# Two of sixteen row maxima per round from half sums and half differences of the key halves

## The chip, the cores and the metric

The kernel runs on one core of a Trainium2 chip. The metric is the device time of one execution in microseconds; the number of a kernel is the median of several runs. Engines are named by their function: TensorE (PE in the rows, its weight loads PEld), VectorE (DVE), ScalarE (ACT), GpSimd (POOL), SyncE (SP, which issues most transfers).

## The reference

A block of attention with a linear memory read, then a feed-forward block, each followed by a layer norm. For this change the softmax of the attention matters:

```python
x: (2, 1024, 256); N_QUERY = 4; N_HEAD = 8; D_HEAD = 8
q = x @ Wq.T;  k = x @ Wk.T;  v = x @ Wv.T
scores = einsum('bsqhd,bthd->bqhst', qh, kh) / sqrt(D_HEAD)
a_dot = einsum('bqhst,bthd->bsqhd', softmax(scores), vh)
a_mem = elu(q) @ memory / (elu(q) @ memory_norm)
x = layernorm(x + (1 - w) * a_dot + w * a_mem)
x = layernorm(x + ffn(x))      # ternary weights, silu gate
```

There are 2 x 4 x 8 = 64 score matrices of 1024 queries by 1024 keys.

## The kernel before, in words

*Tiling.* The attention runs in 32 rounds (`quad(i, c)`, q = 4 i + c): 8 values of i (half of the queries, query group) by 4 of c (batch, half of the heads). A round has 512 queries, 4 heads and 1024 keys. Queries and keys lie in `qop` and `kop` as sums of low-precision pieces, which brings the contraction of 8 to 48 rows (`MAX_ROW`). The first 512 keys lie in partitions 0 to 47 and the second 512 in partitions 64 to 111; the queries are stored twice, in the same partitions. So a score matmul fills the upper or the lower half of the array's rows.

*Two kinds of scores.* The softmax subtracts a row maximum. The maxima of a round are taken ahead of it, from scores with the queries on the partitions: 16 *pairs* p = 4 x head + query tile, each two matmuls of 512 keys (`max_scores`, L1001, one per key half) into two PSUM banks, and one reduction over the 1024 columns on VectorE (`take_max`, L681). Pairs use banks 0 and 1 or 2 and 3 in turn, so pair p waits until pair p - 2 is reduced. The 16 columns of maxima are split into three bf16 pieces on GpSimd (`split_max`, L398), transposed on TensorE (`turn_max`, L1013), copied (L699) and moved by a transfer into three more rows of `qop`. Those rows meet constants in the rows behind the keys in `kop` (`ONE_PAIR`, set on GpSimd at L376), which subtracts the maximum inside the score matmul.

The scores of the round itself have the keys on the partitions: 32 matmuls t of 128 keys by 512 queries (`scores`, L1035), each into one of three PSUM banks in turn, so score t waits for exponential t - 3. ScalarE takes the exponential (L560) into `prob`. TensorE multiplies with V (`times_v`, L1047: 4 instructions, recorded as 8), two blocks behind, and adds up in one bank, which ScalarE copies once a round (`save_acc`, L549).

*The order of a round.* A round is written out as 8 blocks of 4 scores. In block tb TensorE issues: score 4 tb, a pair, scores 4 tb + 1 and 4 tb + 2, a second pair, score 4 tb + 3, and then the products with V of block tb - 2. The pairs run ahead: blocks 0 to 3 of round q take pairs 8 to 15 of round q + 1, blocks 4 to 7 take pairs 0 to 7 of round q + 2. In the last two rounds these run out. Between scores and products, block 4 also holds the transposes of the accumulator of the round before (L1068) and of the maxima. ScalarE takes the 32 exponentials in order, with the copy of the accumulator behind exponential 8, so in block 2. VectorE takes the reductions in order, and in block 4 to 5 the copy of the maxima and the division of the round before (L706, L708). Each engine works through its own queue in the written order, and semaphores join them.

*Before and after the rounds.* A first stage projects the inputs chunk by chunk and takes the first 24 pairs between that work (`early_scores`, `early_max`). The feed-forward block follows the last round.

## Time and profile before

| | before |
|---|---|
| median of 3 runs (lowest, highest) | 867.53 us (866.89, 868.16) |
| the profiled execution | 868.3 us |
| its span, first to last instruction | 866.5 us |
| TensorE busy | 795.6 us (92%) |
| VectorE busy | 761.0 us (88%), of it reductions L681 603.7 |
| ScalarE busy | 624.6 us (72%), of it exponentials L560 532.5 |
| GpSimd busy | 155.6 us (18%) |

The rounds fill the time from about 112 to 747 us, and the granted clock of TensorE is at its full level in nearly all of it (mean 0.96 over the span). Busy time is the union of the records of an engine; TensorE and VectorE records overlap their neighbours, so a busy engine isn't one at its limit. In the rows, a start, a duration and a count stand together where neighbours of one kind are merged; the square bracket gives the idle time before an instruction and what ended it.

### The profile page before, as it was taken

The page shows a single profiled execution, that of the slowest core. Times are in us where ns is not written, and L with a number is a line of the kernel's source. Part 1 is how long each engine was busy: PE and PEld are TensorE (multiplying, and loading weights), DVE is VectorE, ACT ScalarE, POOL GpSimd, SP SyncE. Part 2 cuts the span into 40 slices and gives each one's busy share as a digit, 9 for nine tenths or more (in the row PEclk, how much of TensorE's full clock was granted, in tenths as well). Part 3 has the DMA queues.
Part 4 walks back from the last instruction along what each step waited for, and adds up shares of the span by engine and source line. Part 5 has one row for each costly group of instructions (what it writes and reads, how often), then busy time and mean ns, then how long its engine had stood idle before and what let it go on. Part 6 is the DMA issues. An engine that isn't in the chain of part 4 may idle for free.

```text
span 866.5 us, 14132 instructions
## 1 busy us (share of the span) xinstructions
PE 795.6 (92%) x5068; PEld 248.9 (29%) x5068; DVE 761.0 (88%) x910; ACT 624.6 (72%) x1189; POOL 155.6 (18%) x231
## 2 busy tenths in 40 slices
PE   6548899999999999999999999999999999889886
PEld 3323422222222222222222222222222222235554
DVE  2557789999999999999999999999999997777777
ACT  3503468888888888888888888888888887754432
POOL 5311244430000000000000000000000340144443
PEclk9757769999999999999999999999999999999999
DMA  5423320111000000000000000000000000000001
GB/s 165 119 87 83 91 84 20 69 29 63 25 23 26 22 20 20 20 21 21 20 20 23 24 24 25 24 20 20 20 22 20 20 3 2 2 0 1 26 25 49
DMA packets 16877, 30.42 MB, mean 35 GB/s; under 512 B 4456, under 2 KB 12520, under 8 KB 16104
## 3 DMA queue, kind: packets, MB, share of 16 engines
q1 hardware_dynamic: 15688, 23.24, 8.2%
q10 hardware_dynamic: 1120, 6.29, 2.2%
q8 instruction: 40, 0.66, 0.3%
q14 instruction: 29, 0.24, 0.1%
HBM read 22.97 MB, written 5.77 MB: 33 GB/s over the span
## 4 chain that ended last, share of the span: by engine, by line
PE 75%; DVE 8%; ACT 6%; issue 5%; DMA 3%; SPq 1%; POOL 0%; ACTq 0%; POOLq 0%; DVEq 0%
PE ps L1047 29%; PE ps L1035 23%; PE ps L1001 10%; ACT prob L560 3%; PE ps L1149 3%; PE ps L1164 2%; PE ps L1068 2%; PE ps L974 2%; ACT acc_sb L549 2%; DVE mx L681 2%; DMA k_pieces<-pck 1%; DVE rest L805 1%; DVE rest L801 1%; DMA kop<-k_pieces 1%; DVE kop L761 1%
## 5 line engine op out<-in xcount | busy, mean ns | idle before, releaser
L681 DVE TENSOR_REDUCE mx<-ps 128x1 f32<-128x1024 f32 x512 | 603.7, 1220 | 33.4 <-PE ps L1001 27.2
L560 ACT ACTIVATE prob<-ps 128x512 f32<-128x512 f32 x1024 | 532.5, 605 | 107.7 <-PE ps L1035 107.5
L1035 PE MATMUL ps<-qop,kop 51*128 51x512 bf16 x1024 | 315.5, 386 | 8.8 <-ACT prob L560 5.2
L1047 PE MATMUL ps<-prob,vop 128*32 128x512 f32 x2048 | 273.4, 607 | 3.0
L1001 PE MATMUL ps<-kop,qop 48*128 48x512 f16 x1024 | 263.3, 393 | 13.5 <-DMA kop<-k_pieces 12.1
L1035 PEld LDWEIGHTS ps<-qop,kop 51*128 51x128 f16 x1024 | 77.9, 94 | 354.3 <-ACT prob L560 288.5
L398 POOL TENSOR_TENSOR mpc<-mx,zeros 128x16 bf16<-128x16 f32 x32 | 7.0, 220 | 535.0 <-DVE mx L681 535.0
L1001 PEld LDWEIGHTS ps<-kop,qop 48*128 48x128 bf16 x1024 | 51.6, 94 | 88.0 <-DVE mx L681 67.3
L1047 PEld LDWEIGHTS ps<-prob,vop 128*32 128x32 f32 x2048 | 40.7, 108 | 61.1 <-issue 42.8
L1149 PE MATMUL ps<-qop,upT 128*128 128x512 f16 x128 | 48.6, 379 | 9.4 <-DVE rest L801 9.3
L1149 PE MATMUL ps<-qop,upT_fine 128*128 128x512 f16 x128 | 48.5, 379 | 0.0
L455 POOL TENSOR_TENSOR prob<-rest,coarse 128x512 f16<-128x512 f32 x32 | 33.7, 1052 | 38.2 <-DVE rest L805 38.2
L587 ACT ACTIVATE elu_e<-ps,wscale 128x512 f32<-128x512 f32 x32 | 22.0, 687 | 21.5 <-PE ps L1149 21.5
L805 DVE TENSOR_TENSOR rest<-rest,prob 128x512 f32<-128x512 f32 x32 | 29.4, 920 | 0.0
L974 PE MATMUL ps<-prob,WT 128*128 128x512 f32 (+1 forms) x48 | 28.4, 731 | 0.7 <-ACT prob L486 0.7
L801 DVE SCALAR_TENSOR_TENSOR rest<-ps,hscale,elu_e 128x512 f32<-128x512 f32 x32 | 23.8, 744 | 5.1 <-PE ps L1149 3.1
L937 PE MATMUL ps<-memd,sig 128*128 128x130 f32 x64 | 17.4, 435 | 11.8 <-DVE sig L671 6.0
L579 ACT ACTIVATE prob<-rest 128x512 f16<-128x512 f32 x32 | 20.0, 623 | 11.4 <-DVE rest L801 11.4
L486 ACT ACTIVATE prob<-ps 128x512 f32<-128x512 f32 x8 | 4.6, 592 | 30.1 <-PE ps L950 30.1
L1068 PE MATMUL ps<-identf,acc_sb 112*128 112x112 f32 x128 | 19.2, 272 | 3.0
L1164 PE MATMUL ps<-kop,prob 128*128 128x256 bf16 x192 | 21.4, 273 | 0.0
L1149 PEld LDWEIGHTS ps<-qop,upT 128*128 128x128 bf16 x128 | 12.5, 98 | 27.7 <-DVE rest L801 8.2
(107 smaller groups left out, 430.6 us busy)
## 6 DMA issues: line engine op xcount, KB each, us to landing
qop<-q_pieces SPq DMA_DIRECT2D x64, 192.0 KB
q_pieces<-pcs SPq DMA_DIRECT2D x16, 192.0 KB, 3.3
fraw<-in_L_ffn_W_up ACTq DMA_DIRECT2D x2, 1024.0 KB, 7.9
xr<-in_L_attn_x SPq DMA_DIRECT2D x4, 512.0 KB, 7.4
fraw<-in_L_ffn_W_gate ACTq DMA_DIRECT2D x2, 1024.0 KB, 5.0
fraw<-in_L_ffn_W_down ACTq DMA_DIRECT2D x2, 1024.0 KB, 7.5
kop<-k_pieces SPq DMA_DIRECT2D x8, 192.0 KB
out<-kop SPq DMA_DIRECT2D x3, 512.0 KB, 2.9
```

The costliest lines, as they stand in the source:

```text
L455: pool.tensor_tensor(hp[:, g % 2, 1, rr, :], hid[n % 3][:, :], coarse[:, :].broadcast_to([P, HALF]), ALU.mult).then_inc(hlo_done, 1)
L560: nc.scalar.activation(prob[:, t % PSLOTS, :], ps[:, 4 + slot_of(t) % 3, :], ACT.Exp, scale=SCALE).then_inc(prob_done, 1)
L681: v.tensor_reduce(mx[:, c % 2, p:p + 1], ps[:, 2 * (p % 2):2 * (p % 2) + 2, :], AX.XY, ALU.max, negate=True).then_inc(max_done, 1)
L801: v.scalar_tensor_tensor(out=hid[n % 3][:, :], in0=ps[:, 2 + n % 2, :], scalar=hscale[:, 2:3], in1=silu[n % 2][:, :], op0=ALU.mult, op1=AL ...
L805: v.tensor_tensor(hid[(n - 1) % 3][:, :], hid[(n - 1) % 3][:, :], hp[:, (n - 1) // ER % 2, 0, (n - 1) % ER, :], ALU.subtract).then_inc(hre ...
L974: last = pe.matmul(ps[0:np_, proj_bank(ch, j), :], WT[:, kc, P * j:P * j + np_], xT[:, kc, ch % 2, :], start=(kc == 0), stop=(kc == KC - 1))
L1001: last = pe.matmul(ps[:, 2 * (p % 2) + half, :], qop[rows, c, j, P * st:P * (st + 1)], kop[rows, b, HG * hg + j, :], start=True, stop=True)
L1035: pe.matmul(ps[:, 4 + slot_of(t) % 3, :], kop[rows, b, HG * hg + j, key:key + P], qop[rows, c, j, :], start=True, stop=True).then_inc(scor ...
L1047: pe.matmul(ps[VW * j:VW * (j + 1), ACC, :], vop[:, b, key_tile(t), HG * hg + j, :], prob[:, t % PSLOTS, :], start=(group == 0), stop=(gro ...
L1068: last = pe.transpose(ps[:, MISC, SEL0 + SELW * st:SEL0 + SELW * (st + 1)], acc_sb[0:SELW, c % 2, P * st:P * (st + 1)], identf[0:SELW, 0:S ...
L1149: last = pe.matmul(ps[:, 2 * w + r % 2, :], wt[:, w, kc, P * r:P * (r + 1)], zp[:, g % 2, e, kc, :], start=(kc == 0 and e == 0), stop=(kc ...
L1164: last = pe.matmul(ps[:, DOWN_BANKS[st // 2], DM * (st % 2):DM * (st % 2 + 1)], hp[:, g % 2, e, r, P * st:P * (st + 1)], wt[:, r, :], star ...
```

## The change

For two scores a and b, max(a, b) = (a + b)/2 + |a - b|/2. The change uses this for two of the 16 pairs of each round from round 1 on: pairs 13 and 15, the second and fourth query tile of the fourth head. For that head the halves of sum and difference of the two key halves are prepared once per batch in a new tensor `ksd`: the rows of the first key half times 1/2, and those of the second times 1/2 or -1/2, so that one matmul over 112 rows gives 512 half sums or 512 half differences. An aided pair is then two such matmuls (half difference first), an absolute value of the half differences on ScalarE from PSUM into SBUF (`fold_difference`, in ScalarE's queue behind exponentials 9 and 13), and one instruction on VectorE that adds it to the half sums in PSUM and takes the maximum over 512 columns.

The rest follows from it. The add-max gives the maximum with a positive sign, so the fourth head's constants in `kop` are negative and its other two reductions leave out the negation. The rows of `qop` between 48 and 63 are cleared on GpSimd at the start, as they now meet the zero rows of `ksd`, and the first load of `qop` waits for that. VectorE makes the signs from the identity at the start (`fold_signs`, four small instructions) and scales the keys, for batch 0 between the early reductions 11 and 12 and for batch 1 at the end of round 0 (`fold_keys`, two instructions each).

```diff
--- before.py
+++ after.py
+OPS = 6
+AIDED_HEAD = HG - 1
+AIDED = tuple(TPC * AIDED_HEAD + st for st in (1, 3))
+LOWEST = -3.0e38
+MINUS_ONE_PAIR = -(1.0 + 0x00BC00 / 2 ** 23) * 2.0 ** -7
...
+        ksd = sb("ksd", [GROUP + MAX_ROW, BATCH, 2, NH // HG, HALF], FP16)
+        fold = sb("fold", [P, 4])
+        adif = sb("adif", [P, 2, HALF])
+        both = sb("both", [P, HALF])
...
                 b, hg = c // 2, c % 2
                 src = qd[b, i].rearrange("a (d h) s -> (a d) (h s)", d=DH)[:, HG * HALF * hg:HG * HALF * (hg + 1)]
+                if is_first(i, c):
+                    sp.wait_ge(qop_clear, 1)
                 for half in range(2):
...
                 pool.memset(vop[:, b, :, :, DH:DH + 1], 1.0).then_inc(ops_set, 1)
                 pool.memset(vop[:, b, :, :, DH + 1:VW], 0.0).then_inc(ops_set, 1)
-                pool.wait_ge(ops_set, 4 * b + 2)
+                pool.wait_ge(ops_set, OPS * b + 2)
                 for half in range(2):
-                    pool.memset(kop[GROUP * half + 32:GROUP * (half + 1), b, :, :].rearrange("r h s -> r (h s)").bitcast(F32),
-                                ONE_PAIR).then_inc(ops_set, 1)
-                pool.wait_ge(ops_set, 4 * (b + 1))
+                    tail = kop[GROUP * half + 32:GROUP * (half + 1), b, :, :].rearrange("r (g j) s -> r g j s", g=NH // HG).bitcast(F32)
+                    pool.memset(tail[:, :, 0:AIDED_HEAD, :], ONE_PAIR).then_inc(ops_set, 1)
+                    if half == 0:
+                        pool.wait_ge(ops_set, OPS * b + 3)
+                    else:
+                        pool.wait_ge(ops_set, OPS * b + 5)
+                    pool.memset(tail[:, :, AIDED_HEAD, :], MINUS_ONE_PAIR).then_inc(ops_set, 1)
+                pool.wait_ge(ops_set, OPS * (b + 1))
             pool.wait_ge(const_ready, CONSTS)
+            pool.memset(qop[32:GROUP, :, :, :].rearrange("r c h s -> r (c h s)").bitcast(F32), 0.0).then_inc(qop_clear, 1)
+            pool.wait_ge(qop_clear, 1)
             set_operands(0)
...
                     nc.scalar.activation(zp[:, g % 2, 0, kc, :], ps[:, zbank(g, kc), :], ACT.Copy).then_inc(zhi_done, 1)
+            def fold_difference(q, p):
+                n = aided_nth(q, p)
+                act.wait_ge(dif_ready, n + 1)
+                if n >= 2:
+                    act.wait_ge(max_done, pair_of_aided(n - 2) + 1)
+                nc.scalar.activation(adif[:, n % 2, :], ps[:, 2 * (p % 2) + 1, :], ACT.Abs).then_inc(adif_done, 1)
             def save_acc(i, c):
...
                     nc.scalar.activation(prob[:, t % PSLOTS, :], ps[:, 4 + slot_of(t) % 3, :], ACT.Exp,
                                          scale=SCALE).then_inc(prob_done, 1)
+                    for p in AIDED:
+                        if exists(i, c, 1) and t == 2 * (p - PAIRS // 2) - 1:
+                            fold_difference(q + 1, p)
                     if t == 2 * HG and not first:
...
                     if p == 0 and not (isinstance(i, int) and q < 2):
                         dve.wait_ge(split_step, 4 * (q - 1))
-                    v.tensor_reduce(mx[:, c % 2, p:p + 1], ps[:, 2 * (p % 2):2 * (p % 2) + 2, :],
-                                    AX.XY, ALU.max, negate=True).then_inc(max_done, 1)
+                    if is_aided(q, p):
+                        n = aided_nth(q, p)
+                        dve.wait_ge(adif_done, n + 1)
+                        v.tensor_tensor_reduce(both[:, :], ps[:, 2 * (p % 2), :], adif[:, n % 2, :], 1.0, LOWEST,
+                                               ALU.add, ALU.max, mx[:, c % 2, p:p + 1]).then_inc(max_done, 1)
+                    else:
+                        v.tensor_reduce(mx[:, c % 2, p:p + 1], ps[:, 2 * (p % 2):2 * (p % 2) + 2, :],
+                                        AX.XY, ALU.max, negate=p // TPC != AIDED_HEAD).then_inc(max_done, 1)
...
                     take_max(*at(i, c, 2), range(split, PAIRS // 2))
+                if is_first(i, c):
+                    fold_keys(1)
                 if is_last(i) and c == 2:
...
+            def fold_signs():
+                dve.wait_ge(ident_ready, 2)
+                v.tensor_reduce(fold[:, 2:3], identf[:, 0:MAX_ROW], AX.X, ALU.add).then_inc(fold_ready, 1)
+                v.tensor_reduce(fold[:, 3:4], identf[:, GROUP:P], AX.X, ALU.add).then_inc(fold_ready, 1)
+                dve.wait_ge(fold_ready, 2)
+                v.tensor_scalar(fold[:, 0:1], fold[:, 2:3], fold[:, 3:4], 0.5, ALU.add, ALU.mult).then_inc(fold_ready, 1)
+                v.tensor_scalar(fold[:, 1:2], fold[:, 2:3], fold[:, 3:4], 0.5, ALU.subtract, ALU.mult).then_inc(fold_ready, 1)
+            def fold_keys(b):
+                dve.wait_ge(kop_in[b], 64)
+                dve.wait_ge(fold_ready, 4)
+                for k in range(2):
+                    v.tensor_scalar(ksd[:, b, k, :, :], kop[0:GROUP + MAX_ROW, b, AIDED_HEAD:NH:HG, :],
+                                    fold[0:GROUP + MAX_ROW, k:k + 1], None, ALU.mult).then_inc(ksd_done, 1)
+            fold_signs()
             scale_keys(0)
...
                 take_rest(2, j)
             early_max(11)
+            fold_keys(0)
             early_max(12)
...
                     if not (is_first(i, c) and p < 2):
                         pe.wait_ge(max_done, PAIRS * q + p - 1)
+                    if is_aided(q, p):
+                        if q < 4:
+                            pe.wait_ge(ksd_done, 2 * (b + 1))
+                        for k, ready in ((1, dif_ready), (0, score_a)):
+                            pe.matmul(ps[:, 2 * (p % 2) + k, :], qop[0:GROUP + MAX_ROW, c, j, P * st:P * (st + 1)],
+                                      ksd[:, b, k, hg, :], start=True, stop=True).then_inc(ready, 1)
+                        continue
                     for half in range(2):
```

Left out are the new semaphores, the counting helpers `aided_nth`, `pair_of_aided` and `is_aided` (q > 0 and p in `AIDED`), and two more places where 4 becomes `OPS`.

## Rows read from the trace of the kernel before

**Rows 1.** Busy us of PE, PEld, DVE, ACT, POOL; granted clock, DMA share, GB/s:

```profile
400.00:500.00 100.00, 98.63 (x665) 23.91 (x664) 96.89 (x96) 84.79 (x166) 4.38 (x20) 1.00 0.06 22
```

**Rows 2.** Timeline of VectorE (start, duration, instruction, out<-in, count): three reductions:

```profile
409.90 1.23 DVE L681 TENSOR_REDUCE mx<-ps 128x1 f32<-128x1024 f32 x1
...
411.04 1.22 DVE L681 TENSOR_REDUCE mx<-ps 128x1 f32<-128x1024 f32 x1
...
412.29 1.23 DVE L681 TENSOR_REDUCE mx<-ps 128x1 f32<-128x1024 f32 x1
```

**Rows 3.** Timeline of TensorE and ScalarE, an ordinary block with two pairs:

```profile
411.64 0.39 PE L1035 MATMUL ps<-qop,kop 51*128 51x512 bf16 x1
...
412.06 2.06 ACT L560 ACTIVATE prob<-ps 128x512 f32<-128x512 f32 x4 [0.33 <-PE ps L1035]
...
412.71 0.39 PE L1035 MATMUL ps<-qop,kop 51*128 51x512 bf16 x1
...
413.03 1.06 PE L1047 MATMUL ps<-prob,vop 128*32 128x512 f32 x8
...
414.03 0.39 PE L1035 MATMUL ps<-qop,kop 51*128 51x512 bf16 x1
```

**Rows 4.** Timeline of TensorE, a block of the last rounds, without pairs:

```profile
728.36 0.60 PE L1035 MATMUL ps<-qop,kop 51*128 51x512 bf16 x3
...
729.43 0.39 PE L1035 MATMUL ps<-qop,kop 51*128 51x512 bf16 x1 [0.47 <-ACT prob L560]
...
730.75 0.39 PE L1035 MATMUL ps<-qop,kop 51*128 51x512 bf16 x2
```

**Rows 5.** Timeline of GpSimd, the first step of two splits:

```profile
404.47 0.22 POOL L398 TENSOR_TENSOR mpc<-mx,zeros 128x16 bf16<-128x16 f32 x1 [18.94 <-DVE mx L681]
...
424.51 0.22 POOL L398 TENSOR_TENSOR mpc<-mx,zeros 128x16 bf16<-128x16 f32 x1 [18.94 <-DVE mx L681]
```

**Rows 6.** Groups by line and shape, VectorE: busy, mean ns | idle before:

```profile
L792 DVE TENSOR_TENSOR fraw<-ps,qop 128x512 f32<-128x512 f32 x8 | 5.1, 685 | 0.7 <-ACT qop L541 0.6
...
L744 DVE TENSOR_SCALAR upT_fine<-upT 128x1024 bf16<-128x1024 bf16 x4 | 1.7, 427 | 0.1
```

**Rows 7.** Timeline of ScalarE in block 2, from the copy to exponential 12:

```profile
399.67 0.59 ACT L549 ACTIVATE acc_sb<-ps 128x512 f32<-128x512 f32 x1
...
400.63 0.62 ACT L560 ACTIVATE prob<-ps 128x512 f32<-128x512 f32 x1
...
401.10 0.63 ACT L560 ACTIVATE prob<-ps 128x512 f32<-128x512 f32 x1
...
401.74 0.60 ACT L560 ACTIVATE prob<-ps 128x512 f32<-128x512 f32 x1
```

**Rows 8.** Timeline of TensorE in block 3, scores 14 and 15:

```profile
401.79 0.39 PE L1035 MATMUL ps<-qop,kop 51*128 51x512 bf16 x1
...
402.39 0.39 PE L1035 MATMUL ps<-qop,kop 51*128 51x512 bf16 x1
```

**Rows 9.** Timeline of TensorE at changes between half-height and full-height work:

```profile
731.82 0.39 PE L1035 MATMUL ps<-qop,kop 51*128 51x512 bf16 x1 [0.47 <-ACT prob L560]
...
732.14 0.23 PE L1107 MATMUL ps<-identb,tern 128*128 128x128 bf16 x1
...
74.17 0.59 PE L974 MATMUL ps<-prob,WT 128*128 128x512 f32 x1
...
74.59 0.59 PE L974 MATMUL ps<-prob,WT 128*128 128x512 f32 x1
...
75.12 0.39 PE L1001 MATMUL ps<-kop,qop 48*128 48x512 f16 x2
```

**Rows 10.** Timeline of GpSimd and VectorE near the start:

```profile
9.22 3.65 POOL L376 MEMSET kop<- 32x2048 f32 x2
...
22.59 1.16 POOL L411 TENSOR_TENSOR pcs<-rest,pcs 128x512 bf16<-128x512 f32 x1 [9.72 <-ACT pcs L517]
...
10.43 2.29 DVE L608 TENSOR_REDUCE bound<-xr 128x1 f32<-128x2048 f32 x1 [2.42 <-DMA xr<-in_L_attn_x]
```

More of the change, by code:

```diff
@@ L186, in times_v_done, with aided_nth, pair_of_aided, is_aided @@
             return TILES * q + 2 * HG * (t // (2 * HG)) + HG * (t % 2) + head_of(t) + 1
+        def aided_nth(q, p):
+            return len(AIDED) * (q - 1) + AIDED.index(p)
+        def pair_of_aided(n):
+            return PAIRS * (1 + n // len(AIDED)) + AIDED[n % len(AIDED)]
+        def is_aided(q, p):
+            return q > 0 and p in AIDED
         def rows_of(half, n):
@@ L213, in attention_ffn_kernel @@
         score_a, max_done = sem("score_a"), sem("max_done")
+        fold_ready, ksd_done, qop_clear = sem("fold_ready"), sem("ksd_done"), sem("qop_clear")
+        dif_ready, adif_done = sem("dif_ready"), sem("adif_done")
         split_step, mt_ready, mt_copied = sem("split_step"), sem("mt_ready"), sem("mt_copied")
@@ L302, in load_kop @@
                 sp.wait_ge(pc_out[2], 16 * (2 * b + hs + 1))
-                sp.wait_ge(ops_set, 4 * (b + 1))
+                sp.wait_ge(ops_set, OPS * (b + 1))
                 for r in range(KPIECES):
@@ L1027, in scores @@
                     if isinstance(i, int) and i == 0 and c % 2 == 0:
-                        pe.wait_ge(ops_set, 4 * (b + 1))
+                        pe.wait_ge(ops_set, OPS * (b + 1))
                     pe.wait_ge(mrow_in[c], 32 * (i + 1))
```

## The prediction

> **What bounds the kernel now.** I read the busy table by stretches first. In a stretch of whole rounds VectorE is busy 96.89 of 100 us and ScalarE 84.79 [rows 1]. That invites the reading that VectorE, which takes the 16 maxima of a round, sets the time. The second view, VectorE's own timeline, speaks against it. The second reduction of a block starts 1.14 us after the first (409.90 to 411.04), but the next block's first one only 1.25 us after that [rows 2]. So two reductions need 2 x 1.14 = 2.28 us of a block, and about 0.11 us goes into waiting for scores, which a busy share hides because the records overlap.
>
> The third view, the timelines of TensorE and ScalarE, gives what does set the 2.39 us of a block [rows 3]. The first score starts at 411.64, its exponential at 412.06, 0.42 later. The block's last score starts at 412.71, 0.65 after that exponential, whose PSUM bank it takes over (three banks serve the scores in turn). The products with V follow at 413.03 (0.32), and the next block's first score at 414.03 (1.00). The sum 0.42 + 0.65 + 0.32 + 1.00 = 2.39 is the whole block, and no maximum is in it [rows 3]. The fourth view tests this: near the end two rounds have blocks without maxima. There the first scores start at 728.36 and 730.75, again 2.39 us apart, with the last score at 729.43 [rows 4]. All VectorE work on scores is gone, and the block isn't shorter. A round takes 20.04 us, from one split of the maxima on GpSimd (404.47) to the next (424.51) [rows 5]: six such blocks and two longer ones, as block 2 also copies the accumulator and block 4 also transposes.
>
> **The change, part by part.** *VectorE.* Two reductions of 1024 columns become two add-max instructions over 512. The nearest row with the same operands, one half in PSUM and one in SBUF, takes 0.685 us [rows 6]; the far end is the removed reduction at 1.22 us [rows 2]. I take 0.7. That frees about 0.45 us per aided pair, but on an engine that isn't in the chain: worth nothing.
>
> *ScalarE.* Each aided pair adds one absolute value of 128x512 from PSUM to SBUF. The accumulator copy has that shape; it starts at 399.67 and takes 0.59 us [rows 7]. Exponentials that don't wait start 0.48 apart (400.63, 401.10) [rows 7], so I charge 0.48. Behind it on ScalarE are the exponentials, for which scores wait. Copies, exponentials and absolute values follow each other in the kernel before too, without a table load between them, so I charge none.
>
> Now the place. The first absolute value (pair 13) stands behind exponential 9, in block 2, which is the block with the copy, and the second (pair 15) behind exponential 13 in block 3. I work this through in the times of one round:
> - Exponentials 10 and 11 start at 400.63 and 401.10 without a wait, and exponential 12 at 401.74 [rows 7]. The absolute value takes the place of 10. Its operand is there by then, as TensorE issues it ahead of block 2's last score. So 10 goes to 401.10, 11 to 401.58, and 12 to 402.06, 0.32 late.
> - Score 14 waits for exponential 11: it started at 401.79 [rows 8], 0.69 after it, and now starts at 402.27 (0.48 late).
> - Behind score 14 TensorE has pair 15, then score 15. Before, two scores could stream side by side, as each fills one half of the array's rows: of three scores at 728.36 the first two start together, and all three take 0.60 where one takes 0.39, so the third starts 0.21 later [rows 4]. The half sums and half differences use 112 rows, so each has the array to itself, 0.21 us.
> - A change between half-height and full-height work also costs. After a half-height score the first full-height transpose starts 0.32 later (731.82, 732.14), 0.11 over 0.21. The other way, the projection's passes start 0.42 to 0.43 apart (74.17, 74.59), and the scores behind them 0.53 later (75.12), 0.10 over [rows 9]. I charge 0.10 each way. These are other operations than the new ones; the ends are 0 and 0.20.
> - So score 15 starts at 402.27 + 0.21 + 0.10 + 0.21 + 0.21 + 0.10 = 403.10, instead of 402.39 [rows 8]: 0.71 late. By exponential 12 alone it could go at 402.06 + 0.65 = 402.71.
> - Its products with V follow 0.32 later and block 4's first score 1.00 after them [rows 3]: at 404.42 instead of 403.71, 0.71 late too. ScalarE's second absolute value is hidden by then: after exponentials 12 and 13, itself, 14 and 15 it is free at 402.06 + 5 x 0.48 = 404.46, and exponential 16 can't start before 404.42 + 0.42 = 404.84.
>
> Block 2 itself doesn't grow. Its last score moves by the two or three tenths that pair 13's full-height matmuls take longer, while its products wait for the copy anyway, which ends at 399.67 + 0.59 = 400.26 [rows 7]; what is left over vanishes behind exponential 12. If that cover were gone it would cost about 0.2 more.
>
> The new waits: the add-max of pair 13 waits for its absolute value until about 400.63 + 0.62 = 401.25 and ends near 402.0. Pair 15's matmuls need that bank, but not before 402.58, so even an add-max of 1.22 would just hide. Behind the waiting instruction VectorE has the reduction of pair 14, which waits for its own scores in any case, as the first of a block does [rows 2]. The absolute value of pair 15 starts at 402.06 + 2 x 0.48 = 403.02, so its add-max ends at about 404.4, near where the split started before (404.47, [rows 5]); TensorE's transpose of the split, itself 0.71 later, covers the rest.
>
> Later blocks have no slack to win this back: each is the same chain [rows 3]. So a round grows by 0.71, and 31 rounds hold aided pairs: 31 x 0.71 = 22.0 us.
>
> *Once per run.* Four scalings of key halves, 1024 half-precision columns each. The nearest row, 1024 16-bit columns in SBUF, takes 0.427 [rows 6]; one column per step as in the reduction would be 1.22. Two of them stand between early reductions, where the chain runs through VectorE: 0.85. The other two stand at the end of round 0, where VectorE's 0.11 per block takes part of them: 0.5. GpSimd clears query rows, as many columns as two memsets that took 3.65 together, and then idles 9.72 before its next work at 22.59 [rows 10]: hidden, else 3.65. SyncE's first load of query rows, which now waits for the clearing, needs GpSimd's work of 22.59 first. VectorE's four tiny sign instructions fit into the 2.42 it idles before the first bound [rows 10], else under 1.
>
> The sum is 22.0 + 0.85 + 0.5 = 23.4 us. On the profiled execution (span 866.5, 868.3 with what lies around it) that gives 891.7; on the median of 867.5, which is 0.8 lower, 890.9.
>
> **The rivals.**
> - *VectorE sets the blocks.* Then the removed work comes off: 62 pairs x 0.45 = 28 us, less 1.4 for the scalings: 841. Its place is blocks 2 and 3, and it decides from the point at which two reductions take longer than the score chain. They need 2.28 against 2.39 [rows 2, 3], and blocks without them aren't shorter [rows 4]. The share of 96.89 speaks for it [rows 1]. The Trainium skill, Perfetto Trace Analysis, section Identifying the Most-Contended Engine, says that the engine with the highest occupancy is to be optimised first; it takes occupancy as fair for VectorE and sets matmul busy time aside. By that rule this rival's time would come out. Here the trace disagrees: 2.39 us a block with and without its work. Chance 0.05.
> - *No cost for changing height.* The two 0.10 go: 0.51 x 31 + 1.4 = 17.2, so 884.8. For it: between half-height scores no such gap shows [rows 4]. Against it stand both changes seen [rows 9]. Chance 0.20.
> - *Only ScalarE's queue counts.* The full-height matmuls find gaps, and score 15 goes when exponential 12 lets it: 0.32 x 31 + 1.4 = 11.3, so 878.8. Chance 0.10.
> - *Everything hides.* ScalarE has four exponentials in 2.06 of 2.39 us [rows 3]. If the idle 0.33 of several blocks could be used, only the scalings stay: 868.9. Against it: three score banks don't let ScalarE run ahead. Chance 0.05.
> - *Changes of height cost double.* Two more 0.10: 0.91 x 31 = 28.2, and up to 3 for longer scalings: 898.7. Chance 0.12.
> - *The change doesn't do what it says:* the add-max takes as long as the reduction. By the working above the time stays at the forecast, and this is inside its chance.
>
> **How the numbers follow.** The forecast, 891, has 0.48; with the rivals that is 1.00. The range 879 to 898 leaves out the first and the fourth rival (0.10), about half of the third and a part of the fifth: 0.19 in all. Two tenths of a per cent is about what a measurement of this kernel can tell from no change. Faster: the first rival, 0.05. Same: the fourth, 0.05. Slower: the rest, 0.90.
>
> **What would show it.** Rounds, from one split on GpSimd to the next, grow from 20.04 to about 20.75 us, all of it between the scores of blocks 2 and 4; other blocks keep 2.39. On TensorE score 14 waits for ScalarE, half difference and half sum start 0.21 apart, and score 15 follows 0.3 behind. VectorE is busy less, and idles more. The forecast is wrong if other blocks shrink below 2.39, if score 15 still follows exponential 12 by 0.65, or if the absolute values wait for TensorE or bring a table load with them.

## The result, and the profile after

The changed kernel takes 894.08 us (median of 5 runs, 893.11 to 895.45), the kernel before 867.64 on the same chip (866.89 to 868.88). The ratio is 1.0305 (95% interval 1.0291 to 1.032): 26.4 us slower, where 23.4 were forecast. The profiled execution took 895.45 us, its span is 893.6.

The groups of the page answer to rows 2 and 6: busy us, mean ns of one, then idle time before them.

```profile
L730 DVE TENSOR_REDUCE mx<-ps 128x1 f32<-128x1024 f32 x450 | 533.5, 1220 | 46.6 <-PE ps L1078 41.7
L727 DVE CUSTOM_DVE_ANT_0 both<-ps,adif 128x512 f32<-128x512 f32 x62 | 42.9, 692 | 40.8 <-ACT adif L581 40.8
L581 ACT ACTIVATE adif<-ps 128x512 f32<-128x512 f32 x62 | 39.8, 642 | 0.3 <-PE ps L1073 0.2
```

The add-max does what the change says: 0.69 us against 1.22. The table of windows (columns as in [rows 1]) shows that VectorE's busy share falls from 96.89 to 89.66, and the time still rises:

```profile
400.00:500.00 100.00, 98.73 (x645) 23.80 (x644) 89.66 (x103) 85.66 (x169) 3.50 (x16) 1.00 0.06 22
```

GpSimd's timeline, the first step of two splits [rows 5]. The round grew from 20.04 to 20.80 us (forecast 20.75):

```profile
419.27 0.22 POOL L430 TENSOR_TENSOR mpc<-mx,zeros 128x16 bf16<-128x16 f32 x1 [19.68 <-DVE mx L727]
...
440.07 0.22 POOL L430 TENSOR_TENSOR mpc<-mx,zeros 128x16 bf16<-128x16 f32 x1 [19.69 <-DVE mx L727]
```

TensorE's timeline through blocks 2 and 3 (L1112 a score, L1073 a half difference or half sum), from the first score of block 2 to the first of block 4:

```profile
413.35 0.39 PE L1112 MATMUL ps<-qop,kop 51*128 51x512 bf16 x1
...
415.96 0.39 PE L1112 MATMUL ps<-qop,kop 51*128 51x512 bf16 x1
...
416.87 0.39 PE L1112 MATMUL ps<-qop,kop 51*128 51x512 bf16 x1
417.19 0.39 PE L1073 MATMUL ps<-ksd,qop 112*128 112x512 f16 x1
417.42 0.38 PE L1073 MATMUL ps<-ksd,qop 112*128 112x512 f16 x1
417.73 0.39 PE L1112 MATMUL ps<-qop,kop 51*128 51x512 bf16 x1
...
419.04 0.39 PE L1112 MATMUL ps<-qop,kop 51*128 51x512 bf16 x1
```

Before, the first scores of blocks 2 and 3 stand here on TensorE:

```profile
398.76 0.39 PE L1035 MATMUL ps<-qop,kop 51*128 51x512 bf16 x1
...
401.32 0.39 PE L1035 MATMUL ps<-qop,kop 51*128 51x512 bf16 x1
```

Block 2 takes 415.96 - 413.35 = 2.61, 0.05 more than before (2.56); block 3 takes 3.08 instead of 2.39. Inside block 3 the steps are those of the forecast: score 14 (416.87), half difference 0.32 later (0.31 forecast), half sum 0.23 later (0.21), score 15 0.31 later (0.31). Before, score 15 came 0.60 after score 14 [rows 8]; now it is 0.86.

ScalarE's timeline over the same stretch, from the copy to exponential 13:

```profile
414.27 0.59 ACT L589 ACTIVATE acc_sb<-ps 128x512 f32<-128x512 f32 x1
414.74 0.60 ACT L600 ACTIVATE prob<-ps 128x512 f32<-128x512 f32 x1
415.22 0.62 ACT L581 ACTIVATE adif<-ps 128x512 f32<-128x512 f32 x1
...
416.17 0.65 ACT L600 ACTIVATE prob<-ps 128x512 f32<-128x512 f32 x1
416.65 0.66 ACT L600 ACTIVATE prob<-ps 128x512 f32<-128x512 f32 x1
```

The absolute value (415.22) waits for nothing and takes one place of 0.48 in the queue. Exponential 11 starts at 416.17, and score 14, which takes over its bank, 0.70 later. Exponential 12 starts 3.30 after the start of block 2, where it was 2.98 before: 0.32 late, as forecast. Score 14 starts 3.52 after it instead of 3.03, 0.49 late (0.48 forecast). ScalarE has no idle time between exponential 8 (413.77) and these, so score 14 comes at that time whether block 2 takes 2.56 or 2.61. VectorE, below, idles where the 0.5 us per pair were saved (L727 is the add-max):

```profile
415.98 0.69 DVE L727 CUSTOM_DVE_ANT_0 both<-ps,adif 128x512 f32<-128x512 f32 x1 [0.76 <-ACT adif L581]
416.60 0.08 DVE L727 DVE_READ_ACCUMULATOR2_ANT mx<- 128x1 f32 x1
416.61 1.23 DVE L730 TENSOR_REDUCE mx<-ps 128x1 f32<-128x1024 f32 x1
418.43 0.69 DVE L727 CUSTOM_DVE_ANT_0 both<-ps,adif 128x512 f32<-128x512 f32 x1 [0.60 <-ACT adif L581]
```

What was not forecast is in one round alone, the one in which batch 1's keys are scaled. On GpSimd the splits of rounds 1 and 2 lie 26.07 us apart (before 123.74 to 143.80, 20.06):

```profile
122.85 0.22 POOL L430 TENSOR_TENSOR mpc<-mx,zeros 128x16 bf16<-128x16 f32 x1 [11.08 <-DVE mx L727]
...
129.38 5.45 POOL L455 TENSOR_SCALAR tern<-fraw,wscale 128x2048 bf16<-128x2048 f32 x1
...
148.92 0.22 POOL L430 TENSOR_TENSOR mpc<-mx,zeros 128x16 bf16<-128x16 f32 x1 [14.10 <-DVE mx L727]
```

On VectorE the two scalings (L894) take 2.54 us together, the first of them 2.15 while GpSimd's L455 runs. It ends at 135.11, 0.28 behind the end of L455 (134.83), and the second takes 0.47:

```profile
132.96 2.54 DVE L894 TENSOR_SCALAR ksd<-kop,fold 112x1024 f16<-112x1024 f16 x2
```

On TensorE the next pair waits for the reduction behind them, 1.48 us:

```profile
136.69 0.52 PE L1078 MATMUL ps<-kop,qop 48*128 48x512 f16 x2 [1.48 <-DVE mx L730]
```

And from there the granted clock is down. The round is 5.3 us longer than the later ones, so more is lost behind the wait than in it. The windows around it (the number third from the end is the clock):

```profile
128.00:132.00 4.00, 3.97 (x32) 0.90 (x27) 3.93 (x5) 3.60 (x8) 4.00 (x2) 1.00 0.01 1
132.00:136.00 4.00, 3.19 (x25) 0.65 (x17) 4.00 (x4) 3.19 (x7) 2.83 (x1) 1.00 0.10 39
136.00:140.00 4.00, 3.13 (x15) 0.45 (x15) 4.00 (x4) 1.68 (x3) 0.00 (x0) 0.60 0.13 53
140.00:144.00 4.00, 4.00 (x16) 0.72 (x16) 1.75 (x3) 2.71 (x6) 0.00 (x0) 0.50 0.02 6
144.00:148.00 4.00, 4.00 (x20) 0.66 (x16) 1.42 (x3) 2.08 (x5) 0.00 (x0) 0.62 0.00 0
148.00:152.00 4.00, 3.87 (x31) 1.10 (x25) 3.29 (x6) 2.98 (x6) 2.84 (x5) 1.00 0.01 2
```

Behind that wait the clock is at 0.50 to 0.62, so mostly at 1.2 GHz, from 136 to 148 us, and a window holds 15 to 20 matmuls. With the keys scaled earlier (below), the same three windows hold 24 to 30.

The whole difference of the two spans, 27.1 us, is then: -0.9 up to the split of round 1, +6.0 for the round behind it, 29 later rounds with +0.743 each (their mean), 21.5, and +0.4 at the end: 27.0.

### The profile page after: what moved, and what is told of

Same layout as the page of the kernel before. It is cut to its first block, busy times and chain, and to the rows that moved or that the text cites. A ratio compares the mean times of both kernels' runs of the same rounds, so it can differ in the third digit from the quotient of the medians.

```text
span 893.6 us, 14400 instructions
## 1 busy us (share of the span) xinstructions
PE 819.0 (92%) x5068; PEld 253.2 (28%) x5068; DVE 737.0 (82%) x980; ACT 652.3 (73%) x1251; POOL 159.5 (18%) x236
## 4 chain that ended last, share of the span: by engine, by line
PE 69%; ACT 12%; DVE 8%; issue 6%; DMA 3%; SPq 1%; POOL 0%; ACTq 0%; POOLq 0%; DVEq 0%
PE ps L1124 25%; PE ps L1112 21%; PE ps L1078 8%; ACT prob L600 7%; PE ps L1226 3%; PE ps L1241 2%; PE ps L1145 2%; PE ps L1073 2%; ACT adif L581 2%; PE ps L1044 2%; DVE mx L730 2%; DMA k_pieces<-pck 1%; DVE rest L856 1%; ACT acc_sb L589 1%; DVE rest L852 1%
## 5 line engine op out<-in xcount | busy, mean ns | idle before, releaser
L600 ACT ACTIVATE prob<-ps 128x512 f32<-128x512 f32 x1024 | 539.3, 613 | 107.1 <-PE ps L1112 106.8
L730 DVE TENSOR_REDUCE mx<-ps 128x1 f32<-128x1024 f32 x450 | 533.5, 1220 | 46.6 <-PE ps L1078 41.7
L1112 PE MATMUL ps<-qop,kop 51*128 51x512 bf16 x1024 | 324.6, 386 | 12.0 <-ACT prob L600 5.1
L1078 PE MATMUL ps<-kop,qop 48*128 48x512 f16 x900 | 236.8, 393 | 15.6 <-DMA kop<-k_pieces 12.2
L1112 PEld LDWEIGHTS ps<-qop,kop 51*128 51x128 f16 x1024 | 79.6, 94 | 376.7 <-ACT prob L600 310.9
L727 DVE CUSTOM_DVE_ANT_0 both<-ps,adif 128x512 f32<-128x512 f32 x62 | 42.9, 692 | 40.8 <-ACT adif L581 40.8
L1078 PEld LDWEIGHTS ps<-kop,qop 48*128 48x128 bf16 x900 | 47.8, 94 | 70.9 <-DVE mx L730 49.4
L581 ACT ACTIVATE adif<-ps 128x512 f32<-128x512 f32 x62 | 39.8, 642 | 0.3 <-PE ps L1073 0.2
L1073 PE MATMUL ps<-ksd,qop 112*128 112x512 f16 x124 | 38.5, 393 | 0.0
L630 ACT ACTIVATE elu_e<-ps,wscale 128x512 f32<-128x512 f32 x32 | 22.0, 687 | 21.5 <-PE ps L1226 21.5
L518 ACT ACTIVATE prob<-ps 128x512 f32<-128x512 f32 x8 | 4.6, 592 | 31.1 <-PE ps L1020 30.9
```

Of the source, the lines that this page charges most:

```text
L581: nc.scalar.activation(adif[:, n % 2, :], ps[:, 2 * (p % 2) + 1, :], ACT.Abs).then_inc(adif_done, 1)
L600: nc.scalar.activation(prob[:, t % PSLOTS, :], ps[:, 4 + slot_of(t) % 3, :], ACT.Exp, scale=SCALE).then_inc(prob_done, 1)
L727: v.tensor_tensor_reduce(both[:, :], ps[:, 2 * (p % 2), :], adif[:, n % 2, :], 1.0, LOWEST, ALU.add, ALU.max, mx[:, c % 2, p:p + 1]).then_ ...
L730: v.tensor_reduce(mx[:, c % 2, p:p + 1], ps[:, 2 * (p % 2):2 * (p % 2) + 2, :], AX.XY, ALU.max, negate=p // TPC != AIDED_HEAD).then_inc(ma ...
L1073: pe.matmul(ps[:, 2 * (p % 2) + k, :], qop[0:GROUP + MAX_ROW, c, j, P * st:P * (st + 1)], ksd[:, b, k, hg, :], start=True, stop=True).then ...
L1078: last = pe.matmul(ps[:, 2 * (p % 2) + half, :], qop[rows, c, j, P * st:P * (st + 1)], kop[rows, b, HG * hg + j, :], start=True, stop=True)
```

## The experiments

My theory was that the loop of score, exponential and products sets the round, so that work taken from VectorE is worth nothing, and that the added 0.74 is ScalarE's place in the queue plus the full-height matmuls. The main rival was that VectorE, at 97%, sets it.

**Half the reduction work, in the kernel before.** Every reduction reads 512 columns; the maxima of the second key half are left out.

```diff
-v.tensor_reduce(mx[:, c % 2, p:p + 1], ps[:, 2 * (p % 2):2 * (p % 2) + 2, :], AX.XY, ALU.max, negate=True)
+v.tensor_reduce(mx[:, c % 2, p:p + 1], ps[:, 2 * (p % 2), :], AX.X, ALU.max, negate=True)
```

> The kernel before, with every reduction over the first 512 of its 1024 columns (the second key half is left out of all maxima, so what is subtracted isn't the full maximum). This takes about 0.5 us from each of 16 reductions of a round, eight times what the change freed on VectorE. Theory (the chain first score, exponential, last score, products sets a block): blocks stay at 2.39 us, rounds at 20.05, the time at 867 within 0.3%. Rival (VectorE sets the blocks): rounds fall by more than 1 us until another engine binds, the time below 840.

Measured: 862.08 us, ratio 0.9938 (0.9918 to 0.9959). Its table of windows, and two steps of GpSimd's timeline:

```profile
400.00:500.00 100.00, 97.79 (x669) 24.36 (x665) 54.69 (x95) 85.05 (x165) 4.38 (x20) 1.00 0.06 22
```

```profile
396.93 0.22 POOL L398 TENSOR_TENSOR mpc<-mx,zeros 128x16 bf16<-128x16 f32 x1 [18.94 <-DVE mx L681]
...
416.98 0.22 POOL L398 TENSOR_TENSOR mpc<-mx,zeros 128x16 bf16<-128x16 f32 x1 [18.94 <-DVE mx L681]
```

VectorE's share fell from 96.89 to 54.69, and a round is 20.05 us, as before. So VectorE doesn't set the rounds. The time is 0.6% lower, where I expected at most 0.3%. The 5 us come from ahead of the steady rounds: the split of round 1 is at 116.83 instead of 123.74. Of these 6.9 us, 2.4 are gained by the split of round 0 (87.50 instead of 89.90), where early reductions are in the chain. The rest goes with a higher granted clock (0.94 instead of 0.55 from 105 to 110 us, 0.74 instead of 0.50 from 110 to 115); what raised it isn't shown.

**The absolute value alone, in the kernel before.** Two of 128x512 per round, from a tensor in SBUF, at the places that the change gives them; nothing reads them.

```diff
+            def fold_difference(q, p):
+                n = 2 * (q - 1) + AIDED.index(p)
+                nc.scalar.activation(adif[:, n % 2, :], rest[0][:, :], ACT.Abs).then_inc(adif_done, 1)
...
+                    for p in AIDED:
+                        if exists(i, c, 1) and t == 2 * (p - PAIRS // 2) - 1:
+                            fold_difference(q + 1, p)
```

> The kernel before, with only ScalarE's part added: two absolute values of 128x512 per round in the places of the change (behind exponentials 9 and 13), their operand a tile in SBUF that nobody waits for; maxima as before. Theory: the exponentials behind them come 0.32 us late at exponential 12, block 3 can't win that back, so rounds 20.05 + 0.32 = 20.37 and the time 867.6 + 31 x 0.32 = 877.5. Rival 1 (only the full-height matmuls cost): 867.6. Rival 2 (ScalarE's time counts in full, 2 x 0.48): 897.

Measured: 881.4 us, ratio 1.016 (1.0138 to 1.0182); rounds of 20.52 (GpSimd, 410.81 to 431.33), so +0.48 where 0.32 was expected. Block 3 takes 0.40 more, block 4 0.08. Of the 0.16 above the forecast, ScalarE's timeline shows 0.04: the exponential behind an absolute value from SBUF starts 0.52 after it, not 0.48, so exponential 12 is 0.36 late. Another 0.04 lies between it and score 15 (0.69 instead of 0.65). The 0.08 of block 4 are the second absolute value's: it delays exponential 15, and score 18 waits for that.

```profile
406.96 0.64 ACT L549 ACTIVATE adif<-rest 128x512 f32<-128x512 f32 x1
407.48 2.08 ACT L568 ACTIVATE prob<-ps 128x512 f32<-128x512 f32 x4
```

**The full-height matmuls alone, in the changed kernel.** No absolute value, and the aided pairs are reduced as the others are, over half sums and half differences, so their maxima aren't the reference's.

```diff
-                    for p in AIDED:
-                        if exists(i, c, 1) and t == 2 * (p - PAIRS // 2) - 1:
-                            fold_difference(q + 1, p)
...
-                        v.tensor_tensor_reduce(both[:, :], ps[:, 2 * (p % 2), :], adif[:, n % 2, :], 1.0, LOWEST, ...)
+                    v.tensor_reduce(mx[:, c % 2, p:p + 1], ps[:, 2 * (p % 2):2 * (p % 2) + 2, :],
+                                    AX.XY, ALU.max, negate=p // TPC != AIDED_HEAD)
```

> The changed kernel without its absolute values: the half differences and half sums are made by the full-height matmuls of 112 rows, but VectorE reduces both banks with the old reduction of 1024 columns (so the maxima of the aided pairs are left out). Theory: block 3's last score goes 0.32 + 0.22 + 0.31 = 0.85 behind score 14 instead of 0.60, 0.24 late, and block 2 grows by 0.05, so rounds take 20.05 + 0.29 = 20.34; with some 4 to 5 us once for the scaled keys 880 to 881. Rival (the cost is ScalarE's alone): rounds stay at 20.05, 872. Rival (full-height matmuls cost twice what I charge): rounds 20.6 or more, 888.

Measured: 881.95 us, ratio 1.0173 (1.0145 to 1.0201). Rounds of 20.31, so +0.26; blocks 2 and 3 both take 2.61, the others what they took. TensorE's timeline, from one score over both full-height matmuls (L1064) to the next score:

```profile
412.01 0.38 PE L1103 MATMUL ps<-qop,kop 51*128 51x512 bf16 x1
412.32 0.39 PE L1064 MATMUL ps<-ksd,qop 112*128 112x512 f16 x1
412.55 0.38 PE L1064 MATMUL ps<-ksd,qop 112*128 112x512 f16 x1
412.86 0.39 PE L1103 MATMUL ps<-qop,kop 51*128 51x512 bf16 x1
```

The steps are 0.31, 0.23 and 0.31: a change of height costs about 0.1 more than a stream of 0.21 to 0.23, each way. The two parts together, 0.48 + 0.26 = 0.74, are the 0.74 of the changed kernel. That they meet to the hundredth is in part luck: the absolute values from SBUF hold the queue longer, and their part lies in other blocks (0.40 in block 3 and 0.08 in block 4, while the changed kernel has nearly all of it in block 3 and 0.01 in block 4). This kernel also has the long round at the start (26.4), so that isn't the absolute value's doing.

**The keys of batch 1 scaled earlier, in the changed kernel:** in round 0 between the reductions of pairs 11 and 12, where GpSimd is idle, instead of at its end.

```diff
+                if is_first(i, c):
+                    take_max(*at(i, c, 1), range(PAIRS // 2, PAIRS - 4))
+                    fold_keys(1)
+                    take_max(*at(i, c, 1), range(PAIRS - 4, PAIRS))
...
-                if is_first(i, c):
-                    fold_keys(1)
```

> The changed kernel, with the two scalings of batch 1's keys moved in round 0 from its end to between VectorE's reductions of pairs 11 and 12, where GpSimd does nothing. Theory: in the changed kernel the first of them takes 2.15 us instead of 0.47 as GpSimd works beside it, TensorE runs dry behind it and its clock falls to half, so that round 1 takes 26.1 us, 5.3 more than the later ones. Moved, the pair costs under 1 us and round 1 takes 20.8 to 21.5, the time 889 to 890; rounds stay at 20.80. Rival (the clock falls in the first rounds in any case): 894.

Measured: 889.9 us, ratio 1.0272 (1.0247 to 1.0296). VectorE's and GpSimd's timelines:

```profile
116.55 0.87 DVE L896 TENSOR_SCALAR ksd<-kop,fold 112x1024 f16<-112x1024 f16 x2
```

```profile
122.86 0.22 POOL L430 TENSOR_TENSOR mpc<-mx,zeros 128x16 bf16<-128x16 f32 x1 [11.09 <-DVE mx L727]
...
143.15 0.22 POOL L430 TENSOR_TENSOR mpc<-mx,zeros 128x16 bf16<-128x16 f32 x1 [8.30 <-DVE mx L727]
```

The same two scalings take 0.87 instead of 2.54, the round 20.29 instead of 26.07, and the granted clock is 1.00 in every window from 128 to 152 us, here the window that was at 0.50 in the changed kernel:

```profile
140.00:144.00 4.00, 3.86 (x24) 0.87 (x21) 2.84 (x6) 3.80 (x9) 0.66 (x3) 1.00 0.03 12
```

The later rounds stay at 20.79. The place of the scalings thus costs 5.8 us in this stretch; the profiled spans differ by 5.7 (893.6 against 887.9), the medians by 4.2. That GpSimd's work beside a scaling holds it up fits both places, and a third: in the changed kernel the first scaling of batch 0 starts at 79.57 beside GpSimd's L443 (78.81 to 79.97), takes 0.67 and ends 0.27 behind it, as the one in round 0 ends 0.28 behind L455. A scaling at the old place without GpSimd's work wasn't tried.

**Aided pairs in blocks 0 and 1, in the changed kernel:** the third head's pairs 9 and 11, away from the copy.

```diff
-AIDED_HEAD = HG - 1
+AIDED_HEAD = HG - 2
...
-                    pool.memset(tail[:, :, 0:AIDED_HEAD, :], ONE_PAIR).then_inc(ops_set, 1)
+                    pool.memset(tail[:, :, :, :], ONE_PAIR).then_inc(ops_set, 1)
```

> The changed kernel with the third head aided instead of the fourth: pairs 9 and 11, so that the absolute values stand behind exponentials 1 and 5, in blocks 0 and 1, where no copy of the accumulator stands. Theory: four exponentials and one absolute value, 5 x 0.48 = 2.4 us, fit an ordinary block, so ScalarE costs nothing there, and only the full-height matmuls stay, 0.22 in each of two blocks: rounds 20.05 + 0.44 = 20.49 and the time 894.1 - 31 x 0.3 = 884.7. Rival (ScalarE's added work counts wherever it stands): rounds 20.8, 894.

Measured: 885.51 us, ratio 1.0217 (1.0195 to 1.024), rounds of 20.48 (GpSimd, 394.73 to 415.21). The place next to the copy thus costs 0.32 of the 0.76 between 20.04 and 20.80, as much as exponential 12 was late by the copy and an absolute value in one block. The rest remains.

**Does a shorter loop help more? Products ahead of the last score, in the kernel before.** The loop contains the last score and the products behind it, so I issued the products first.

```diff
-                    scores(i, c, HG * tb + 3)
...
                         times_v(*at(i, c, -1), TB - 2 + tb)
+                    scores(i, c, HG * tb + 3)
```

> The kernel before, with one move on TensorE: a block's last score is issued behind the products with V instead of ahead of them. Theory: the last score's wait for the first exponential (0.65) then no longer holds up the products; the chain of 2.39 is broken, and VectorE's two reductions (2 x 1.14 = 2.28 us) set the blocks, so rounds take 19.3 to 19.6 and the time is 843 to 853. Rival (TensorE's own work sets the 2.39): 867 within 0.5%. Rival (the late last score delays ScalarE's next exponentials): slower than 868.

Measured: 941.2 us, ratio 1.0838 (1.0809 to 1.0866). A miss: I had the sign wrong, and the last rival held. TensorE's timeline, one block:

```profile
405.10 0.39 PE L1035 MATMUL ps<-qop,kop 51*128 51x512 bf16 x2
...
406.18 0.39 PE L1035 MATMUL ps<-qop,kop 51*128 51x512 bf16 x1 [0.25 <-ACT prob L560]
...
406.71 1.07 PE L1047 MATMUL ps<-prob,vop 128*32 128x512 f32 x8
...
407.71 0.39 PE L1035 MATMUL ps<-qop,kop 51*128 51x512 bf16 x2
```

The block is 2.61 now. With three banks the last score, now behind the products, hands its late exponential on to the third score of the next block (406.18), which waits for it. The wait moved and grew, and was not removed.

**The products in two halves, in the kernel before.** Scores 0 and 1, a pair, the products of 256 queries, scores 2 and 3, a pair, the products of the other 256; the copy one exponential earlier. The streams over which ScalarE works are then spread evenly.

```diff
                     scores(i, c, HG * tb)
+                    scores(i, c, HG * tb + 1)
                     if exists(i, c, ahead):
                         max_scores(*at(i, c, ahead), [first])
-                    scores(i, c, HG * tb + 1)
+                    if tb > 1:
+                        times_v(i, c, tb - 2, (0,))
...
                     scores(i, c, HG * tb + 2)
+                    scores(i, c, HG * tb + 3)
...
-                        times_v(i, c, tb - 2)
+                        times_v(i, c, tb - 2, (1,))
```

> The kernel before with TensorE's order in a block rewritten: scores 0 and 1, the first pair, the products with V of queries 0 to 255, scores 2 and 3, the second pair, the products of queries 256 to 511; the accumulator is copied behind exponential 7 instead of 8. Theory: half of the products now lies in each wait for an exponential, so the chain of 2.39 us no longer holds; TensorE needs about 4 x 0.22 + 2 x 0.45 + 4 x 0.10 = 2.2 us per block, ScalarE 1.95, and VectorE's two reductions, 2.28, set the blocks: rounds 19.1 to 19.6, the time 838 to 853. Rival (more changes between half-height work and products cost more than the chain): 867 or slower.

Measured: 825.26 us, ratio 0.9517 (0.9489 to 0.9544), rounds of 18.78. It beats both kernels, by more than I expected, and a block of two halves takes 2.22, less than the 2.28 at which I thought VectorE would stop it. TensorE's timeline, one half block of 1.11 us, and the table of windows:

```profile
402.40 0.39 PE L1035 MATMUL ps<-qop,kop 51*128 51x512 bf16 x2
402.63 0.38 PE L1001 MATMUL ps<-kop,qop 48*128 48x512 f16 x2
402.94 0.64 PE L1049 MATMUL ps<-prob,vop 128*32 128x256 f32 x8
403.51 0.39 PE L1035 MATMUL ps<-qop,kop 51*128 51x512 bf16 x2
```

```profile
400.00:500.00 100.00, 98.33 (x1058) 26.26 (x1050) 99.83 (x101) 94.70 (x177) 5.29 (x24) 1.00 0.07 24
```

Two scores stream side by side, then two pair halves, then the products, with no wait between them: 0.23 + 0.31 + 0.57 = 1.11.

**Is VectorE the bound now, at 99.83%?** The same kernel with every reduction over 512 columns (second key half left out of the maxima, the edit of the first experiment).

> The order with split products, without aided pairs, and every reduction over the first 512 columns only (the second key half is left out of all maxima). In that order VectorE shows no idle time in a round of 18.79 us, but TensorE's half blocks of 1.11 us add up to the same 18.79 without a wait for it. Theory: TensorE sets the round there, VectorE is only just in time, so rounds stay within 18.7 to 18.8 and the time within 1% below 825 (the early reductions may give a few us). Rival (VectorE sets the round): rounds fall below 18.3, the time below 812.

Measured: 819.14 us, ratio 0.9443 (0.9422 to 0.9463), rounds of 18.74 (GpSimd, 396.49 to 415.23). The table of windows:

```profile
400.00:500.00 100.00, 98.32 (x1057) 25.80 (x1057) 62.02 (x102) 94.91 (x177) 4.37 (x20) 1.00 0.06 23
```

No. VectorE at 99.83 or at 62.02, the round is the same within 0.05. TensorE's queue sets it: 16 half blocks of 1.11 are 17.8 (not the whole round, as the expectation says), the transposes take 0.64 more, and the rest of 0.3 to 0.4 is a wait for the copy of the accumulator. But VectorE is full as well with split products: 16 reductions that start 1.135 apart and 0.62 for the copy of the maxima and the division are 18.78. The two limits nearly coincide there, so by this sum a quicker TensorE alone would have gained nothing more. Of the 8.1 us between the two profiled spans, 7.1 lie ahead of the split of round 1 again.

**The change on top of the split products,** with the keys scaled earlier: aided pairs 13 and 15, and then, in a second kernel, 9 and 11 with the absolute value behind the block's last exponential.

```diff
-                        if exists(i, c, 1) and t == 2 * (p - PAIRS // 2) - 1:
+                        if exists(i, c, 1) and t == 2 * (p - PAIRS // 2) + 1:
```

> The same order of TensorE with the two aided pairs (and the scalings of batch 1's keys early in round 0). Theory: where VectorE sets the blocks the change has something to win, but in the two aided blocks TensorE then needs 2.2 + 0.3 us, above VectorE's 2.28 in the others and 1.95 here, so it loses about 0.2 to 0.3 us per aided block against the run without aided pairs: 10 to 20 us slower than that run. Rival (VectorE's relief of 0.45 per pair comes off): 28 us faster than that run.

> The order with split products and two aided pairs in the cheapest places I know: pairs 9 and 11 (blocks 0 and 1, away from the copy), each absolute value behind the last exponential of its block, so that no exponential waits for the half differences. Theory: ScalarE then costs nothing, and the two full-height matmuls with the changes of height make two half blocks 1.43 us long instead of 1.11: rounds 18.79 + 0.64 = 19.43, the time 825.3 + 31 x 0.64 = 845. Rival (VectorE's relief of 0.9 a round comes off): rounds of 18, below 815. Rival (ScalarE's queue decides as in the run before with pairs 13 and 15): rounds of 20, above 860.

Measured: 872.58 us for the first, ratio 1.007 (1.0044 to 1.0096), and 853.5 for the second, 0.9827 (0.9801 to 0.9852); rounds of 20.29 and 19.71, where split products alone have 18.78. Both are worse than expected. ScalarE's timeline of the first: its absolute value waits for the half difference, and the exponentials queue behind it.

```profile
405.38 0.60 ACT L581 ACTIVATE adif<-ps 128x512 f32<-128x512 f32 x1 [0.44 <-PE ps L1075]
405.87 2.06 ACT L600 ACTIVATE prob<-ps 128x512 f32<-128x512 f32 x4
```

ScalarE's share of 94.70 without it doesn't mean that no idle time is left: its records of 0.60 overlap, and 33 of them at 0.48 would need 15.8 of 18.78 us. But the exponentials start 0.49 and 0.62 apart in turn (402.21, 402.83, 403.32), so the idle time lies in pieces of about 0.14, too small for an absolute value of 0.48. That this is what makes it so dear is my reading; no run tests it. The second place costs less, 28 instead of 47 us, and is still a loss. Its two aided half blocks take 1.43 and 1.46, as expected; what was not expected is 0.16 more of waiting for the copy, which stands behind the second absolute value there, and 0.11 more in the half block with the transposes.

## Why the prediction was right, and where it missed

- *The bound.* "VectorE sets the blocks" had 0.05, and it was wrong: half of VectorE's work gone leaves rounds of 20.05. The 0.11 us of waiting per block and the blocks without maxima [rows 2, 4] had said so against the 96.89 [rows 1]. By the Trainium skill, Perfetto Trace Analysis, section Identifying the Most-Contended Engine, VectorE was to be optimised first; in the kernel before the measurement decides otherwise. In the split kernel, at 99.83%, halving its reductions gained 0.05 a round, as TensorE needs nearly the same time.
- *ScalarE's place.* Forecast: exponential 12 is 0.32 late and score 14 0.48. Measured from the start of block 2: 0.32 and 0.49. The copy's block is where it hurts, as the move to blocks 0 and 1 showed.
- *Full-height matmuls.* Forecast 0.31, 0.21, 0.31; measured 0.32, 0.23, 0.31, and alone they cost 0.26 a round. So "no cost for changing height" and "costs double" were both wrong.
- *Block 2 doesn't grow.* It grew by 0.05, but as forecast this vanishes behind ScalarE's queue, which sets score 14. Score 14's 0.49 and 0.26 more up to score 15 give the round of +0.74 (forecast 0.71), 21.5 us over 29 rounds.
- *Once per run: the term that was mis-sized.* The step "The other two stand at the end of round 0, where VectorE's 0.11 per block takes part of them: 0.5" failed. I took the price of a scaling from a row without asking what GpSimd does at that time, and the slack from a round in its steady state. The scalings took 2.54 instead of 0.85, TensorE waited 1.48, and the granted clock fell to 0.5 to 0.6 for 12 us: +6.0 for the round, 5.3 more than for the later ones. Placed elsewhere, 5.8 us of it vanish.
- *The stage ahead of the rounds.* I charged 0.85 for the first two scalings. They took 1.0, and the split of round 0 comes 1.6 us later (91.51 against 89.90), but that of round 1 0.9 earlier. Of the 2.5 us between them 2.2 lie in two places on TensorE and go with its clock: the four projection matmuls behind the split take 1.93 us instead of 3.59 (granted clock 0.76 instead of 0.50 from 90 to 95 us), and the reads of the linear memory at 107 us another 0.5 less (0.66 instead of 0.55 from 105 to 110, 0.79 instead of 0.50 from 110 to 115). What raised the clock stays open: with the keys scaled earlier the stretch from split to split is 31.3 us as in the changed kernel, but the kernels with the full-height matmuls alone and with pairs 9 and 11, which hold the same first scalings, take 33.6 there, like the kernel before (33.8).
- In sum, -0.9 + 6.0 + 21.5 + 0.4 = 27.0 measured in the spans, against 22.0 + 1.35 forecast. The range of 879 to 898 held, but the part beyond the forecast came from a stall that none of the rivals named, and that the time came so near the forecast is in part luck: in the profiled executions the stall's 5.3 us stand against the 2.5 us ahead of the rounds, which the forecast didn't name either.

## What to carry to other kernels

A busy share of 97% doesn't show that an engine sets the time: look for the same block without its work, or halve that work, before moving it to another engine. Where a loop of one engine's result and another's bank sets the time, an instruction put into a queue of that loop costs what the idle time at its place doesn't cover (here 0.32 a round in ScalarE's queue next to the copy, and nothing in blocks 0 and 1), and the gain lies in how the long streams are spread over the loop (here 5%, by issuing the products in two halves). Work done once has its price by what runs beside it: a wait of 1.5 us on TensorE, with the clock low behind it, went with a round longer by 5.3 us than its neighbours.

## What the runs showed that I had not expected

- Two scalings of 112x1024 half-precision columns on VectorE took 2.54 us beside a GpSimd instruction and 0.87 where GpSimd was idle. In two places the first scaling ended 0.27 to 0.28 us behind the GpSimd instruction that ran when it started.
- After a wait of 1.48 us TensorE's granted clock was 0.50 to 0.62 in three windows of 4 us; without that wait (keys scaled earlier) it was 1.00 in all of them.
- An absolute value from SBUF holds ScalarE's queue for 0.52 us, one from PSUM for 0.48.
- The add-max leaves a second instruction, a read of its accumulator, of 0.08 us.
